# A selective scan with a gated expert layer on eight cores: sorted-eight top two, small operations of half 1 moved between engines, and four first layers of half 0 by split float32r

### Which function is being tuned?

```python
# per sequence x: 512 x 128; sa, ca, ga, sb, cb, gb from silu(c) @ wmod; |ga|, |gb| kept at 0.25 or more
h = layernorm(x) * (1 + ca) + sa
xc, z = split(h @ in_proj_w.T + in_proj_b)
xs = silu(causal_conv4(xc))
A  = -exp(clip(A_log, -5, 2))                              # 128 x 32
Bm, Cm = xs @ B_w.T + B_b, xs @ C_w.T + C_b                # 32 states
dt = clip(softplus(xs @ dt_w.T + dt_b), 0.001, 0.2)
state = clip(state * exp(dt * A) + dt * B_t * x_t, -10, 10)   # over 512 tokens, 128 x 32 states
y = sum_n C_t[n] * state[:, n]
out = (y * silu(z)) @ out_w.T + out_b + h
x = x + ga * (ln_g * normalise(out) + ln_beta)
h = layernorm(x) * (1 + cb) + sb
logits = h @ Wg                                            # 16 experts
_, topi = top_k(logits, 2)
gates = softmax(where(mask(topi), logits, -inf))           # two gates of a token are not zero
y = sum_e (silu(h @ W1[e] + b1[e]) * (h @ W11[e] + b11[e]) @ W2[e] + b2[e]) * gates[:, e]
z = silu(h @ Ws1 + bs1) * (h @ Ws11 + bs11) @ Ws2 + bs2    # shared layer, two slices of 256
x = x + gb * (y + z)
```

### What does the change do?

- Top two: `max` gives the eight largest logits of a token in order and `max_index` their places; the gates are made from the difference of the first two. In half 1 the exponential is e to that difference by `pow` on GpSimd, and ScalarE loads the silu table at `norm2`.
- Half 1's clip, centring, ratio steps and U move from VectorE to GpSimd, and so do the seeds of its groups: GpSimd multiplies, ScalarE copies them into the banks. Half 0's second normalisation (`norm2`) is done by ScalarE, with a shift made by GpSimd.
- The first layers of half 0's first four (two shared slices, two experts) run as float32r products of split parts. The weights of these four are split in half 0's scan (`hi` on ScalarE, `lo` on GpSimd); before, in half 1's. Of half 1's other weights, VectorE subtracts two low parts where it did 14, and GpSimd the rest.
- The order of items at both turns changes; the first four gate rows come by one DMA; the shared bias and the last expert are added to the result in other steps.

```diff
@@ -53,7 +54,7 @@
 WE_B1, WE_B11 = WE - 2 * MH, WE - MH
 EARLY_W = 0
 AHEAD = 3
-DEDICATED, LOWS = 4, [0, 0, 0, 1, 3]
+DEDICATED, LOWS, LOW_FROM = 4, 2, 2
 NBIAS, LOW = NE * MH, 64
...
-        out += [("gate_t", 1)] * (x == NE + SHARED)
-        out += [("second", x)] + [("acc_from", 1)] * (x == NE + SHARED) + [("acc", x - 1)] * (x > NE + SHARED)
-        return out + [("lo", DEDICATED + LOWS[-1] + x - NE)] * (x - NE < NE - DEDICATED - LOWS[-1])
+        e = x - NE
+        out += [("gate_t", 1)] * (e == 4) + [("b2", 1)] * (e == 5)
+        out += [("second", x)] + [("acc", x - 1)] * (e > SHARED) + [("acc_shared", 1)] * (e == 7)
+        low = DEDICATED + LOWS + e - LOW_FROM
+        return out + [("lo", low)] * (DEDICATED + LOWS <= low < NE)
 
     items = [("exp", 0), ("ub", 0), ("steps", 1), ("exp", 1), ("ratios", 0)]
     w = EARLY_W
     for u in range(HALF):
         beside = {0: [("inv", (0, j)) for j in range(SIZES[0])] + [("inv", (1, j)) for j in range(AHEAD)], 4: [("store_rows", 1), ("load_bias", 0)], 6: [("soft", 1)],
-                  7: [("sums", 1)], 8: [("mods", 0)], 9: [("guards", 0)], 10: [("bias", 0)], 12: [("brows", 0)],
-                  14: [("bias_low", 0)], 16: [("res", 0)]}.get(u, [])
...
+                  14: [("bias_low", 0)], 16: [("res", 0)], 17: [("seeds", 0)]}.get(u, [])
         if u >= 4 and w < NE:
             beside = beside + [("load_w", w)]
             w += 1
+        if u >= 10 and u % 2 == 0 and u < 10 + 2 * DEDICATED:
+            beside = beside + [("hi", u // 2 - 5), ("lo", u // 2 - 5)]
         items += unit(u, beside)
-    first = [([], [("gate_y", 0), ("mid0", 0)]),
-             ([("warm", 6), ("mid1", 0)], [("mid2", 0), ("warm", 6)]),
-             ([("mid3", 0), ("logits", 0), ("h1", 0), ("h1", 1)], [("mid4", 0), ("mid4b", 0), ("act1", 0), ("act1", 1)]),
-             ([("mid5", 0), ("gate_t", 0)], [("h11", 0)] + q(0) + q(1) + h1(2) + h1(3) + [("gate_rows", 0)])]
-    x, split = 0, 0
+    first = [([("seeds", 1)], [("gate_y", 0), ("mid0", 0)]),
+             ([("warm", 6), ("mid1", 0)], [("mid2", 0), ("warm", 6), ("norm2", 0)]),
+             ([("mid3", 0), ("logits", 0), ("h1", 0)], [("low_h2", 0), ("mid4", 0), ("act1", 0)]),
+             ([("h11", 0), ("mid5", 0), ("gate_t", 0)], q(0) + h1(1) + [("gate_rows", 0)] + q(1) + h1(2) + h1(3))]
+    x = 0
     for u in range(HALF, NU):
         v = u - HALF
         weights = [("load_w", w)] if w < NE else []
         w += len(weights)
         if v < len(first):
-            items += unit(u, weights + first[v][0], None, first[v][1], [("norm2", 0)] * (v == 2))
+            items += unit(u, weights + first[v][0], None, first[v][1])
         else:
             beside = list(weights)
-            if v >= 8 and v % 3 == 0 and split < DEDICATED:
-                beside += [("hi", split), ("lo", split)]
-                split += 1
             items += unit(u, beside, x, last=u == NU - 1)
             x += 1
-    items += [("prod", NU - 1)] + sums(NU) + [("gate_y", 1), ("res", 1)]
+    items += [("prod", NU - 1), ("res", 1)] + sums(NU) + [("gate_y", 1)]
     rest = [[("hid", y)] + [("h11", y + 1)] * (y + 1 < NE) + [("second", y)] for y in range(x, NE)]
-    mids = [[("mid0", 1), ("second", x - 1)], [("mid1", 1)], [("mid2", 1)], [("norm2", 1), ("mid3", 1)]]
-    for j, m in enumerate(mids):
-        items += m
-        if rest:
-            items += rest.pop(0)
-            if not rest:
-                items += [("warm", 6)]
-        if j < 3:
-            items += [("hi", e) for e in range(DEDICATED + 5 * j, min(DEDICATED + 5 * j + 5, NE))]
-        items += [("lo", e) for e in range(DEDICATED + LOWS[j], DEDICATED + LOWS[j + 1])]
-        if j == 3:
-            items += [("low_h2", 1)]
-    for r in rest:
-        items += r
+    groups = [("hi", e) for e in range(DEDICATED, NE)]
+    items += [("mid0", 1), ("second", x - 1)] + rest[0] + groups[:5] + [("mid1", 1)] + groups[5:10] + [("mid2", 1), ("warm1", 2)]
+    items += rest[1] + groups[10:] + [("norm2", 1)] + [("lo", DEDICATED + j) for j in range(LOWS)] + [("mid3", 1), ("low_h2", 1)]
     items += [("h1", NE), ("logits", 1), ("h1", NE + 1), ("h11", NE), ("h11", NE + 1), ("mid4", 1), ("act1", NE), ("act1", NE + 1)]
-    after = {NE: [("mid4b", 1)], NE + 1: [("mid5", 1), ("fin", 0)]}
+    after = {NE + 1: [("mid5", 1)], NE + 2: [("fin", 0)], NB * NE - 1: [("rest", 1), ("last", 1)]}
     for y in range(NE, NB * NE):
         items += second_half(y) + after.get(y, [])
-    items += [("acc", NB * NE - 1), ("fin", 1)]
     return items
 
...
@@ -461,6 +459,28 @@
                     pool.wait_ge(c_loaded[step % CRING], 16 * (step // CRING + 1))
                     r = chunk(Ct[step % CRING], n, k)
                     gp.tensor_tensor(r, r, chunk(IV[step % IRING], n, k), ALU.mult).then_inc(s("wc_done"), 1)
+                elif what == "seeds":
+                    a, z = (0, FIRST[NG - 1]) if i == 0 else (FIRST[NG - 1], N)
+                    pool.wait_ge(s("saved"), NG - 1 + i)
+                    pool.wait_ge(s("r_ready"), 2)
+                    gp.tensor_tensor(SC[:, a:z], SC[:, a:z], R[1][:, a:z], ALU.mult).then_inc(s("seed_ready"), 1)
+                elif what == "clip":
+                    pool.wait_ge(s("dtl_ready"), i + 1)
+                    gp.tensor_scalar(blk(DT, i), blk(DT, i), 0.001, 0.2, ALU.max, ALU.min).then_inc(s("clipped"), 1)
+                elif what == "centre":
+                    m = CHUNK // 2 - 1
+                    pool.wait_ge(s("c0_ready"), 1)
+                    c, c0 = (blk(t, i).rearrange("p (k t) -> p k t", k=KC) for t in (CC, C0))
+                    gp.tensor_tensor(c, c0, c0[:, :, m:m + 1].broadcast_to([P, KC, CHUNK]), ALU.subtract).then_inc(s("c_ready"), 1)
+                    pool.wait_ge(s("c_ready"), i + 1)
+                    own(gp.tensor_tensor(kap[:, i * KC:i * KC + 1], CC[:, i * TB - 1:i * TB], c0[:, 0:1, m], ALU.add))
+                    own.wait()
+                    gp.tensor_tensor(kap[:, i * KC + 1:(i + 1) * KC], c[:, 0:KC - 1, CHUNK - 1], c0[:, 1:KC, m], ALU.add
+                                     ).then_inc(s("kap_ready"), 1)
+                elif what == "u":
+                    own(gp.tensor_scalar(blk(DT, i), blk(DT, i), -1.0 / LIMIT, None, ALU.mult))
+                    own.wait()
+                    gp.tensor_tensor(blk(U, i), blk(DT, i), blk(XS, i), ALU.mult).then_inc(s("u_ready"), 1)
                 elif what == "guards":
                     pool.wait_ge(s("gab_in"), 2)
                     pool.wait_ge(s("ld_c2"), 32)
...
                     pool.wait_ge(s("hi_ready"), i + 1)
+                    if i >= DEDICATED:
+                        pool.wait_ge(s("hid_done"), NE + i + 1 - DEDICATED - LOWS + LOW_FROM)
                     gp.tensor_tensor(W1L[i][:, :], W[i][:, 0:2 * H], W1H[i][:, :].bitcast(F32), ALU.subtract
                                      ).then_inc(s("lo_ready"), 1)
                 elif what == "gate" and i >= SHARED:
                     n = i - SHARED
                     t = tiles(S[i % SRING][:, :], TB)
                     pool.wait_ge(s("q_done"), i + 1)
-                    pool.wait_ge(g_loaded[n % GRING], 16 * (n // GRING + 1))
-                    gp.tensor_tensor(t, t, GR[n % GRING].unsqueeze(1).broadcast_to([P, MH, TB]), ALU.mult
+                    if n < GRING:
+                        pool.wait_ge(s("g_first"), 16)
+                    else:
+                        pool.wait_ge(g_loaded[n % GRING], 16 * (n // GRING))
+                    gp.tensor_tensor(t, t, gate_tile(n).unsqueeze(1).broadcast_to([P, MH, TB]), ALU.mult
                                      ).then_inc(s("sg_ready"), 1)
 
...
@@ -559,16 +592,22 @@
                 if b == 0:
                     pe.wait_ge(w_loaded[e], 16)
                 part = [slice(c0 + m * P, c0 + (m + 1) * P) for m in range(MH)]
-                if b:
+                if b or e < DEDICATED:
                     if e < DEDICATED:
                         pe.wait_ge(s("lo_ready"), e + 1)
+                    elif e >= DEDICATED + LOWS:
+                        pe.wait_ge(s("lo_ready"), e + 1 - LOWS)
                     else:
                         pe.wait_ge(s("lod_ready"), e - DEDICATED + 1)
+                    if b == 0:
+                        for m in range(MH):
+                            mm(to[m], brows[1 if c0 else 0][0:KB, :], bsel[0:KB, e * MH + m:e * MH + m + 1].broadcast_to([KB, TB]),
+                               start=m == 0, stop=False, skip_group_check=True)
                     for m in range(MH):
-                        mm(to[m], W1H[e][:, part[m]], h2H[:, :], start=m == 0, stop=False, skip_group_check=True)
+                        mm(to[m], W1H[e][:, part[m]], h2H[:, :], start=b > 0 and m == 0, stop=False, skip_group_check=True)
                         mm(to[m], W1L[e][:, part[m]], h2H[:, :], start=False, stop=False, skip_group_check=True)
-                    if x == NE:
```

(146 more changed lines are left out.)

95 lines of the change are left out of this document (54 added, 41 removed).

### What does the profiler show before the change?

How to read it: one execution, slowest core, us unless ns; L and a number is a source line. 1 busy time by engine, 2 the same in 40 slices (tenths; PEclk the granted TensorE clock), 3 DMA queues, 4 the chain that set the end, 5 groups by cost and what they waited for, 6 DMA issues and landing times.

```text
span 252.3 us, 3883 instructions; the slowest of 8 cores (247.7 to 252.3 us)
## 1 busy us (share of the span) xinstructions
PE 185.3 (73%) x1142; PEld 164.7 (65%) x1142; DVE 207.0 (82%) x403; ACT 154.2 (61%) x432; POOL 118.8 (47%) x129
## 2 busy tenths in 40 slices
PE   0781044555454499849989899998979986999993
PEld 0541044444444388738978788886869985999993
DVE  2467699999999989997799999999975558788664
ACT  2368799977787494651869686685709463233330
POOL 5100768569995641801786596969771100000000
PEclk9997555557775755976999999999997999999998
DMA  6208994699999998000433513220000000000000
GB/s 144 93 10 152 228 290 174 63 304 291 321 229 279 289 373 311 13 3 7 148 115 97 200 28 107 78 44 21 1 3 0 0 3 21 0 3 1 0 3 21
DMA packets 11636, 28.17 MB, mean 112 GB/s; under 512 B 3392, under 2 KB 6368, under 8 KB 11616
## 3 DMA queue, kind: packets, MB, share of 16 engines
q1 hardware_dynamic: 10576, 26.92, 37.5%
q10 hardware_dynamic: 1040, 1.01, 1.4%
HBM read 27.52 MB, written 0.41 MB: 111 GB/s over the span
## 4 chain that ended last, share of the span: by engine, by line
PE 30%; DVE 26%; DMA 15%; issue 13%; POOL 10%; ACT 4%; DVEq 0%; ACTq 0%; POOLq 0%; SPq 0%
DVE e L965 11%; DMA Bt<-bc_rows 7%; PE y_sum L603 5%; DMA Ct<-bc_rows 4%; POOL Bt L452 4%; PE f L579 4%; PE y_sum L551 3%; PE e L603 3%; POOL Ct L463 3%; DVE DD L959 2%; DMA wmod_sb<-in_wmod 2%; PE f L568 2%; PE f L573 2%; PE f L569 2%; POOL S L496 2%
## 5 line engine op out<-in xcount | busy, mean ns | idle before, releaser
L551 PE MATMUL y_sum<-Ct,y_order 128*128 128x128 f32 (+1 forms) x280 | 50.7, 344 | 42.5 <-DVE Ct L975 42.5
L551 PEld LDWEIGHTS y_sum<-Ct,y_order 128*128 128x128 f32 x280 | 47.4, 251 | 46.8 <-DVE Ct L975 32.1
L751 ACT ACTIVATE e<-CC,absA 128x128 f32<-128x128 f32 x217 | 65.6, 354 | 19.4 <-DVE Ct L975 16.2
L965 DVE TENSOR_TENSOR_SCAN e<-DD,e 128x774 f32<-128x774 f32 (+1 forms) x34 | 63.6, 1871 | 0.3
L463 POOL TENSOR_TENSOR Ct<-Ct,IV 128x384 f32<-128x384 f32 (+1 forms) x40 | 42.0, 1052 | 24.2 <-ACT IV L762 23.2
L452 POOL TENSOR_TENSOR Bt<-Bt,U 128x384 f32<-128x384 f32 (+1 forms) x39 | 41.0, 1053 | 18.5 <-DMA Bt<-bc_rows 18.5
L579 PE MATMUL f<-h2T,WE 128*128 128x256 f32 x144 | 39.0, 395 | 0.0
L819 ACT ACTIVATE S<-f,WE 128x256 f32<-128x256 f32 x36 | 15.0, 471 | 25.3 <-PE f L573 25.3
L762 ACT ACTIVATE IV<-CC,negA 128x256 f32<-128x256 f32 x64 | 28.9, 496 | 0.5 <-ACT gT L798 0.5
L603 PE MATMUL y_sum<-WE,HID 128*128 128x128 f32 x208 | 28.4, 281 | 0.2 <-DVE HID L1062 0.2
L579 PEld LDWEIGHTS f<-h2T,WE 128*128 128x128 f32 x144 | 25.8, 200 | 2.3
(11 more groups left out here) (190 smaller groups left out, 303.6 us busy)
## 6 DMA issues: line engine op xcount, KB each, us to landing
WE<-in_wexp SPq DMA_DIRECT2D x18, 386.0 KB, 15.8
Bt<-bc_rows SPq DMA_DIRECT2D x6, 768.0 KB, 8.5
Ct<-bc_rows SPq DMA_DIRECT2D x6, 768.0 KB, 12.0
Bt<-bc_rows SPq DMA_DIRECT2D x4, 896.0 KB, 13.9
Ct<-bc_rows SPq DMA_DIRECT2D x4, 896.0 KB, 14.6
GR<-gate_rows SPq DMA_DIRECT2D x12, 128.0 KB, 3.2
GR<-gate_rows ACTq DMA_DIRECT2D x4, 128.0 KB, 3.0
cs<-in_consts SPq DMA_DIRECT2D x1, 336.0 KB, 4.3
```

The costliest lines, as they stand in the source:

```text
L551: last = mm(YSA[:, cols], y_order[:, :], Ct[step % CRING][:, j * TB + cols.start:j * TB + cols.stop], start=first and j == 0, stop=False, ...
L751: last = A(eb(i)[:, j * SEG + 1:(j + 1) * SEG].rearrange("p (t w) -> p t w", w=2), c, ACT.Exp, scale=absA[:, n0 + j:n0 + j + 1])
L965: own(V.tensor_tensor_scan(e, DD[i % 2][:, 0:n * SEG], e, 0.0, ALU.subtract, ALU.min))
```

### How fast was the old version?

| what | value |
|---|---|
| time, median of 3 runs | 253.5 us (253.47 to 254.33) |
| the profiled execution | 254.23 us, span 252.3 us (slowest core; the others 247.7 to 251.2) |
| busy in the span | PE 185.3, PEld 164.7, DVE 207.0, ACT 154.2, POOL 118.8 us |
| 30 to 60 us, scan of half 0 | PE 12.8, DVE 28.5, ACT 26.6, POOL 21.5; DMA share 0.82; PE clock 0.56 |
| 60 to 88 us, scan of half 0 | PE 14.2, DVE 26.2, ACT 20.4, POOL 22.8; DMA share 0.99; PE clock 0.68 |
| 88 to 112 us, turn of half 0 beside the first units of half 1 | PE 19.5, DVE 21.7, ACT 15.7, POOL 9.4; PE clock 0.71 |
| 112 to 124 us, first experts of half 0 | PE 11.8, DVE 8.3, ACT 5.4, POOL 3.7; PE clock 0.77 |
| 124 to 187 us, scan of half 1 beside the experts of half 0 | PE 58.1, DVE 61.5, ACT 43.1, POOL 51.4; PE clock 1.00 |
| 187 to 206 us, turn of half 1 | PE 17.3, DVE 9.9, ACT 11.6, POOL 2.3; PE clock 0.91 |
| 206 to 247 us, experts of half 1 | PE 38.9, DVE 32.1, ACT 13.9; PE clock 1.00 |
| VectorE means | clip 314 ns, centring 426 ns, U 420 ns, ratio steps 156 and 155 ns, h2L 426 ns, yg 424 ns |
| VectorE waiting, 112 to 124 us | 0.97 us for PE (first layers), 0.80 us and 1.69 us for ACT |
| POOL waiting for the inverses of ACT | 3.39 us at 75 us, 4.38 us at 86 us |

### Faster or slower?

Change in run time: -3.0%.

The time went from 253.61 us (253.47 to 254.33, 4 runs) to 245.92 us (244.97 to 247.26, 4 runs): ratio 0.9695, 95% interval 0.9646 to 0.9745.

The account below looks back on a forecast made before the run. VectorE was taken to bound 124 to 187 us (busy 61.5 of 63) and TensorE the time after 206 us. Gains of 2.7, 1.9, 0.6, 1.0, 0.5, 1.3, 1.3 and 0.3 summed to 9.6 us: 244.0 us, range 239.5 to 249.0.

Parts of the forecast that it names:

- Top two and gates: Routing of half 0: about eleven operations, 2.1 us, replace 3.2 us up to the end of pick and 0.8 after, saving 1.9.
- the limit for all 41 us of that stage: Half 1's expert stage: after 206 us TensorE is the limit and its 41 us stay.
- 1.5 us of small steps: Scans: half 1's clip, centring, U and ratio steps leave VectorE; with the seeds 3.7 us, 2.7 counted because of row reloads.
- would hold its new work: Scans: GpSimd waits 3 to 4 us for inverses in each step, which should hold the operations it gets.
- strongest counter-case: GpSimd's in-order queue stalls VectorE a microsecond in half 0's later steps, and routing queues behind exponentials on ScalarE: 254.5 us; no chance given.
- The split first layers of half 0: After half 0's routing: a shorter first layer at the low clock and one broadcast instead of four give back 1.0 us.
- The second normalisation on ScalarE: Routing of half 0: the 1.97 us X2n leaves VectorE, which waits for it and does h2L at 0.43; net 0.6 us.
- 2.2 us from their rows: Scans: the seeds leave VectorE, 1.9 us and 0.3 us for the other two engines.
- the table load: Turn to half 1's experts: the load of 1.28 us comes early, giving 1.3 us.
- The 0.5 us of the residual product: Turn to half 1's experts: res leaves the way, giving 0.5 us.
- 1.3 us for the second normalisation: Turn to half 1's experts: it no longer stands behind HID with its 1.18 us wait, giving 1.3 us.
- The tail: End of the kernel: a gain of 0.3 us.

### Why was the prediction right in sum, and wrong in several of its terms?

The kernel was predicted at 244.0 us, between 239.5 and 249.0, against 253.5 before; it took 245.9. The main cause of the gain is the sorted-eight top two: on the kernel before, without any other part of the change, it took the time from 254.9 to 250.2 us, 0.982 of itself (0.9793 to 0.9846), where the whole change gave 0.9695 (0.9646 to 0.9745): 1.8 of 3.05 per cent. Two stretches that took the same on all cores lost 3.3 us by it (1.96 from the gating to the gates of half 0, 1.37 in half 1's expert stage), half 1's scan 0.3; another 0.7 us lie where the granted clock differed too. That the sum came out is luck, as its terms did not. (253.5 less the 9.6 us of its terms is 243.9.)

Units are numbered from 1 to 40, 20 for each half. HID is VectorE's product of an expert's two first layers, which TensorE's second layer takes in; h2H and h2L are the high and low part of the activations that the split first layers need.

1. **Top two and gates.** Half 0 was forecast at 1.9 us of gain, and the stretch from the gating to the gates lost 2.0 us with the top two alone. What the forecast left out is half 1. There it was taken to be hidden behind TensorE, which was called the limit for all 41 us of that stage; closed gaps of TensorE were named only for the low end of the range, without a size. But the old top two, 2.4 us of VectorE operations in a row, stood between the first and the second HID, and TensorE waited 1.1 us for that HID at the very start of the stage; with the top two alone the stage went from 42.33 to 40.96 us, and with the whole change to 40.30. An engine that is full in the mean still has gaps at the start of a stage. The last 0.7 us are argued, not isolated: TensorE waited 1.0 us for the gates of half 1 (its shared bias) before and with the top two alone, and no longer in the whole change, which moves the bias to a later expert.

2. **Half 0's scan.** The forecast took 1.5 us of small steps (clip, centring, ratio steps, U) off VectorE, less 1.0 for row transfers, and held that GpSimd, which waited 3 to 4 us in each group of states, would hold its new work. This step failed: half 0's scan was to gain 0.5 us and lost 2.5 from its fifth unit on. With the small steps put back on VectorE half 0's scan was slower by only 0.5 us, so they gave about what was counted. But the weight splits cost 3.2 us there: without them, and with the first layers of half 0 by float32 again, the 9th to the 21st unit took 38.49 us, with them 41.70. The new wait, and not the work, was the larger part: GpSimd's subtraction of the low part needs ScalarE's copy of the high part, and that copy stood in ScalarE's queue behind exponentials that wait for VectorE. With the same splits, only GpSimd's part two units later, the stretch took 39.73 us: 2.0 us was the wait, 1.2 the work. These 1.2 us stand in one unit, where a subtraction and another GpSimd operation of 1.26 us come between two C rows and VectorE waits 1.47 us; the other three subtractions cost nothing. The forecast named a stall of GpSimd's in-order queue as its strongest counter-case; that happened, at this size, and the other gains outweighed it. The transfers were not what cost the 3.2 us: without the splits the time came back with the DMA engines as busy as before (99 to 100 per cent).

3. **The split first layers of half 0.** They were to give part of 1.0 us. With float32 layers in their place, and the splits back in half 1's scan, the kernel was faster: 0.959 of before in place of 0.9695. From the gates of half 0 to the fifth unit of half 1, cores that were granted the full clock took 5.8 us with the split form and 5.9 with float32 (with the top two alone 5.3: the rest of the change cost 0.5 us here, where 1.0 was forecast as a gain). Only at the low clock (0.50 granted in both stretches) did the split form gain: from the start of one layer's bias product to that of the next it took 1.84 us (114.73 to 116.57 in the trace of after) against 2.13 us (114.16 to 116.29 in that of before), at the full clock 1.01 us (118.33 to 119.34) against 0.98 (105.28 to 106.26). The forecast's 1.71 us for four float32 matmuls is 1.91 there (112.81 to 114.72), its 1.5 us for six of the split form was right (115.28 to 116.77). This part of the change cost 3.2 us in half 0's scan, gave back 0.37 in half 1's, and gained nothing at the layers at the full clock.

4. **The second normalisation on ScalarE.** Forecast as 0.6 us of gain. VectorE lost the 1.97 us operation, and got a wait of 1.79 us for ScalarE and h2L at 0.62 us. The kernel with the new top two alone, with the old normalisation and no h2L, went from the gating to the gates in 15.14 us, the whole change in 15.82: it lost 0.7 us in this stretch instead. With h2L and half 0's h2H out it was 15.62, so most of the 0.7 belongs to the moved normalisation and the new order of the items together; these two were not told apart. What the trace of after shows is that the normalisation on ScalarE ends at 105.60 us, and that the activations for the logits start at 107.27, behind six exponentials of half 1's scan (1.82 us) in ScalarE's queue; the forecast's counter-case had named this too.

5. **Half 1's scan.** It gained 3.9 us. The seeds (the values that carry a group's states over from half 0) were forecast at 2.2 us from their rows; the four of them in this stretch had 2.05. Putting them back on VectorE cost 0.83 us, since they ran at 0.16 us again: the two long ones of before (0.57 and 1.15 us) had stood beside GpSimd operations, one of them a subtraction of the splits, which the change has moved to half 0's scan. This is the long seed of before, and the GpSimd operation it met:

```profile
170.47 1.15 DVE L950 TENSOR_TENSOR e<-SC,R 128x6 f32<-128x6 f32 x1
```

```profile
170.31 1.28 POOL L489 TENSOR_TENSOR W1L<-WE,W1H 128x512 fp32r<-128x512 f32 x1 [2.07 <-ACT W1H L786]
```

   The seed ends at 171.62, GpSimd's subtraction at 171.59; the one of 0.57 us ended at 154.30, a GpSimd multiplication beside it at 154.27. The Trainium skill, page "SBUF — State Buffer", section "SBUF: two separate sides", says that VectorE and GpSimd share a port pair by an exclusive lock, which a VectorE operation with two SBUF inputs needs against a GpSimd operation that reads SBUF, and that the one that comes second waits for the whole instruction of the other. By that rule, the trace agrees: a seed that starts 0.16 us behind the subtraction ends 0.03 us behind it. By units, the three with these seeds lost 0.28, 0.69 and 1.27 us: three times 0.28 for the seed itself (0.83 us) and 1.4 us for the two that were too long. The fifth unit of half 1 lost 1.65 us (6.12 to 4.47). Before, VectorE waited 1.69 us there for exponentials that stood on ScalarE behind four DMA issues (1.80 us, with one issue 0.35); with the top two alone this unit took 5.78 us, and the 1.31 us left are as long as ScalarE stood idle behind the issues. Together that is 3.9. With the seeds back on VectorE and the splits still away no seed was long, so the 1.4 us go when either of the two leaves. The 1.65 us are read from the traces; no run isolated them.

6. **The turn to half 1's experts.** Forecast 3.1 us, measured 2.3 by the medians. Of it a part is the clock: before, five of eight cores took 15.0 us or more for the turn, with a granted clock of 0.69 to 0.74 in the 5 us behind the gating (the lower of the two levels, 1.2 and 2.4 GHz, for part of them), and the other three 14.0 us at 1.00; after, all took 12.81 at 1.00. Like for like the edit gave 1.2 us. The failed step is the table load, counted as 1.3 us of gain since it left the way of the first activation. It went to a place behind 14 casts (7.39 us without a gap) and in front of h2H, for which VectorE then waited 2.53 us. With everything before it sooner, ScalarE's queue is what the turn waits for: at the full clock h2H began 8.09 us behind the gating before and 8.76 after, and the way from there to the first HID fell from 5.91 to 4.07 us. The 0.5 us of the residual product showed only at the low clock: at full clock the statistics began 1.23 us behind the gating both before and after. The 1.18 us wait of HID, part of the forecast's 1.3 us for the second normalisation, belongs to the low clock in part too: on core 1 it was 0.55.

7. **The tail** was forecast at 0.3 us and measured 0.3.

So the sum was near by luck, by terms that cancel: 2.0 us of half 1's expert stage were not counted, and half 1's scan gave 3.9 us, not the seeds' 2.2; the other way went 3.2 us of splits, the routing of half 0 up to the fifth unit with 1.8 us in place of 3.5, and the turn of half 1 with 2.3 in place of 3.1. GpSimd's twelve new subtractions in half 1 are worth nothing: with them back on VectorE the stage took the same 40.30 us and the kernel 245.8.

### What carries over to other kernels?

Work moved to an engine with slack is cheap only if it brings no new wait: look where the operand it needs stands in the other engine's queue, and try the second half of a handshake some iterations behind the first (here two units of distance gave back 2.0 of 3.2 us). Before an engine's work is called hidden in a stage where another is full, read that other engine's waits in the first microseconds of the stage. And take apart a change of many edits: here one edit gave more than half of the net gain, and another cost 2.8 us (3.2 less 0.4). Compare a stretch only between cores that were granted the same clock: the turn of half 1 took 14.0 us on three cores of the kernel before and 15.0 or more on the five at a lower clock, with no edit between them.
